# P V products of an attention group in two visits of TensorE in place of four

**Profile.** The page is one execution under the profiler, slowest core; times in us unless marked ns, Lnnn a source line. Parts: engine busy times, 40 slices in busy tenths (PEclk is TensorE's granted clock), DMA queues, the critical chain, the costliest instruction groups (busy, mean ns, idle before and its releaser), DMA issues.

```text
span 732.0 us, 12964 instructions
## 1 busy us (share of the span) xinstructions
PE 647.0 (88%) x4010; PEld 385.0 (53%) x4010; DVE 440.5 (60%) x1165; ACT 288.7 (39%) x483; POOL 342.5 (47%) x455
## 2 busy tenths in 40 slices
PE   8997999999999999997799699956999999999930
PEld 5552334444444444443235577844777777777720
DVE  3497688877888688866254766212555545555516
ACT  2413346655665466545674221101222222222215
POOL 6594223332333233322242477770666666666644
PEclk9955799999999999999698899986999999999975
DMA  6575408070626200061000134563666666666658
GB/s 222 146 179 122 154 6 208 20 244 1 220 43 173 48 4 2 4 143 37 2 2 2 53 109 151 179 203 96 97 108 112 109 110 111 109 109 110 105 106 282
DMA packets 53041, 77.63 MB, mean 106 GB/s; under 512 B 6187, under 2 KB 47827, under 8 KB 52059
## 3 DMA queue, kind: packets, MB, share of 16 engines
q1 hardware_dynamic: 37699, 56.08, 27.3%
q0 software_dynamic: 14448, 19.31, 16.0%
q10 hardware_dynamic: 832, 1.44, 0.6%
HBM read 42.68 MB, written 33.74 MB: 104 GB/s over the span
## 4 chain that ended last, share of the span: by engine, by line
PE 68%; DVE 13%; POOL 9%; issue 5%; DMA 3%; ACT 1%; SPq 0%; ACTq 0%; DVEq 0%; POOLq 0%
PE S2P L1066 13%; PE PVP L826 11%; PE S1P L801 10%; PE S1P L1079 9%; POOL expert_rows L537 9%; PE S2P L817 9%; DVE NM L1169 6%; PE S1P L804 3%; PE S2P L1011 2%; PE MIS L902 2%; PE MIS L926 2%; PE S2P L738 2%; PE MIS L1058 1%; PE PVP L1058 1%; DMA acc<-ATT,QS 1%
## 5 line engine op out<-in xcount | busy, mean ns | idle before, releaser
L1169 DVE TENSOR_REDUCE NM<-S1P 128x1 f32<-128x384 f32 (+2 forms) x352 | 203.4, 599 | 74.8 <-PE S1P L804 68.0
L638 ACT ACTIVATE ATT<-S2P 128x1024 f32<-128x1024 f32 (+1 forms) x192 | 163.8, 880 | 79.0 <-PE S2P L817 76.4
L549 POOL DMA_INDIRECT acc<-ATT,QS x79 | 123.0, 1557 | 88.9 <-DVE ATT L1434 74.0
L526 POOL COPY VC<-VA 128x8 f32<-128x8 f32 x128 | 24.7, 193 | 238.5 <-ACT ATT L638 238.3
L801 PE MATMUL S1P<-KS,QS 72*128 72x256 bf16 (+1 forms) x472 | 128.5, 318 | 8.6 <-DVE NM L1169 6.7
L817 PE MATMUL S2P<-QS,KS 75*128 75x512 bf16 (+1 forms) x352 | 105.2, 379 | 7.4 <-ACT ATT L638 7.2
L1066 PE MATMUL S2P<-W,ATT 128*128 x316 | 108.8, 467 | 0.4 <-DVE ATT L1419 0.4
L826 PE MATMUL PVP<-ATT,VC 128*32 128x512 f32 (+3 forms) x1024 | 100.3, 471 | 0.0
L801 PEld LDWEIGHTS S1P<-KS,QS 72*128 72x128 bf16 x472 | 43.4, 100 | 102.4 <-DVE NM L1169 73.5
L804 PE MATMUL S1P<-MQ,IDB 128*128 128x128 bf16 (+1 forms) x352 | 87.6, 249 | 0.0
L692 ACT ACTIVATE ATT<-S2P 128x176 f32<-128x176 f32 x79 | 25.1, 318 | 153.8 <-PE S2P L1066 153.8
(11 more groups left out here) (217 smaller groups left out, 741.6 us busy)
## 6 DMA issues: line engine op xcount, KB each, us to landing
QS<-expert_rows SPq DMA_DIRECT2D x79, 136.5 KB, 2.5
QS<-q_parts SPq DMA_DIRECT2D x21, 384.0 KB
W<-in_w SPq DMA_DIRECT2D x2, 3168.0 KB, 12.2
W<-acc SPq DMA_DIRECT2D x16, 256.0 KB, 5.6
q_parts<-W SPq DMA_DIRECT2D x12, 256.0 KB, 5.2
QS<-in_w SPq DMA_DIRECT2D x1, 2816.0 KB
expert_rows<-PADX SPq DMA_DIRECT2D x17, 136.5 KB, 2.4
k_parts<-W SPq DMA_DIRECT2D x24, 96.0 KB, 6.7
```

The lines of the kernel that those rows point to most:

```text
L549: nc.gpsimd.indirect_dma_start(acc[n % 2], bass.IndirectOffsetOnAxis(XS[n % BUFS][:, D:D + 1].bitcast(U32), 0), YS[n % 4], None, compute_o ...
L638: nc.scalar.activation(dst, src, ACT.Exp, scale=SCALE).then_inc(exp_done, 1)
L1169: nc.vector.tensor_reduce(NM[:, q, s % G * GH + h0:s % G * GH + h0 + nh], banks[i % len(banks)][:, 0:nh * w].rearrange("p (h k) -> p h k", ...
```

**Timings so far.**

- median time: 732.2 us
- profiled execution: time, span: 733.77 us, 732.0 us
- TensorE busy over the span: 647.0 us (88%)
- VectorE busy over the span: 440.5 us (60%)
- ScalarE busy over the span: 288.7 us (39%)
- GpSimd busy over the span: 342.5 us (47%)

**Reference program.**

```python
q = (x @ Wq).reshape(b, t, H, HD).transpose(0, 2, 1, 3)
k = (x @ Wk).reshape(b, t, G, HD).transpose(0, 2, 1, 3)
v = (x @ Wv).reshape(b, t, G, HD).transpose(0, 2, 1, 3)
...
scores = jnp.einsum('bhqd,bhkd->bhqk', q, k)
scores = jnp.where(causal, -jnp.inf, scores)
attn = jax.nn.softmax(scores / jnp.sqrt(jnp.float32(HD)), axis=-1)
ctx = jnp.einsum('bhqk,bhkd->bhqd', attn, v)
ctx = jnp.swapaxes(ctx, -2, -1).reshape(b, t, D)
x = _layernorm(x + ctx @ Wo)
```

**Change tried.** The product of key tile 0 moves behind the fourth pass 1 tile, next to that of key tile 1; the product of key tile 2 moves next to that of key tile 3. The pass 1 tiles and pass 2 tiles keep their order among themselves. The branch for groups without pass 1 tiles is not touched.

```diff
                     fill(0)
                     s2_tile(s, 3)
                     fill(1)
-                    pv(s, 0)
                     output(0)
                     fill(2)
                     output(1)
...
                     fill(3)
                     if max_half is not None:
                         maxima(max_half, s)
+                    pv(s, 0)
                     pv(s, 1)
                     fill(4)
                     s2_tile(s, 5)
                     fill(5)
                     ahead(0)
                     fill(6)
+                    fill(7)
                     output(2)
-                    pv(s, 2)
-                    fill(7)
                     output(3)
                     ahead(1)
                     fill(8)
+                    pv(s, 2)
                     pv(s, 3)
                     fill(9)
                     ahead(2)
```

**Estimate beforehand.** TensorE was taken to bound the kernel, busy 48.64 of 50 us, VectorE close behind. Regular groups add 6 us, groups with split maxima 4, output projection takes off 1, summed as about 10 us: 742 us, range 734 to 752.

**Outcome.** The kernel now needs 2.9% more time.

The changed kernel takes 752.68 us (median of six runs, 750.60 to 758.38) against 732.07 us before (six runs): 20.6 us more, ratio 1.0288, 95% interval 1.0266 to 1.0311. Some executions of an unchanged kernel are disturbed (747 us, and once 2175 us, beside some 733), and such slow runs are left out of every comparison here. The profiled execution is the longest of the six: 758.38 us, with a span of 756.6 us; the shortest five lie between 750.60 and 755.61 us.

A forecast was written before the change was run, and what follows sets the result against it.

The forecast's parts named there:

- 15 regular groups: Groups without split maxima or output projection: net 0.4 us more in each, 6 us in all.
- six groups in which VectorE also splits maxima: In these groups VectorE is later still, so 0.7 us more in each, 4 us in all.
- three with the output projection: In these groups the projection work covers the wait: 0.3 us less in each, 1 us in all.
- main cause: Third score tile, fill(2): waits 0.6 us until VectorE, after normalising the previous group, has reduced fill(0) and freed its bank.
- The waits: Per regular group: fill(2) waits 0.6 us for fill(0)'s bank; fill(7), right after fill(6), waits 0.3 us for fill(5)'s reduction.
- 0.27 us for each visit saved, 0.5 us a group: TensorE, two visits fewer per group: each saves about 0.15 us fixed product time plus a score tile shortened from 0.39 to 0.27.
- the four terms: For each of two visits saved: about 0.15 us fixed product time, and the following score tile at 0.27 instead of 0.39 us.

**Why the prediction was right in sign and too low.**

Forecast were 742 us (734 to 752) and slower; measured are 752.7 us, just above the range, and twice the loss: 20.6 in place of 10 us (the forecast's terms as written, 6 and 4 less 1, add up to 9). In the two profiled executions groups 1 to 25 differ by 20.7 us, and these can be set against the terms: 15 regular groups 9.7 us (forecast 6), six groups in which VectorE also splits maxima 9.7 (forecast 4), three with the output projection 1.8 less (forecast 1 less), and group 1, 3.1 us (forecast nothing).

**The main cause was named rightly.** The first P V product used to run between the second and the third score tile, while VectorE normalised the previous group and only then reduced the first score tile. These tiles share two banks of PSUM, the memory that TensorE writes, so the third needs the first one reduced. Without the product in between, TensorE waits 0.58 us for it in every regular group. With the first product's move alone the kernel took 751.8 us, practically the whole loss of 20.6 us; with the other move alone 733.4 us, no loss; and with VectorE's two reductions put ahead of the normalisation in 16 groups, both moves kept, a regular group fell from 9.61 to 9.11 us and the kernel to 746.1 us, while the same reordering without the moves changed nothing (731.6 us).

**The waits were sized about right.** Forecast were 0.6 us at the third score tile and 0.3 at the eighth; the trace has 0.58 and 0.21.

**The step that failed first: "0.27 us for each visit saved, 0.5 us a group".** A visit is a stretch in which TensorE does P V products, and the forecast took the entry and exit of two visits off each group. In a regular group TensorE's busy time fell by only 0.14 us, from 8.96 to 8.82. Of the four terms two held: each merged pair is 0.13 to 0.14 us shorter. The shorter score tile behind a visit that is gone was to give the other half, but that tile is now the one that waits, and after the wait it takes 0.39 and 0.34 us on the chain, where directly behind a visit it took 0.32 and 0.27: no gain but 0.07 us lost each. So a regular group lost 0.65 us (0.79 of waits less 0.14 saved) and not 0.4. Over 15 such groups that is 9.7 us in place of 6. The groups with the output projection became 0.6 us shorter, not the 0.3 forecast, but the saving of 0.5 us isn't seen there either: TensorE's busy time fell by 0.21 us, and the rest is less waiting, as the projection waited 0.20 us for VectorE in place of 0.80 and the eighth score tile a new 0.20. The Trainium skill says in TensorEngine Tiling (Array Packing), Key Properties, that changing the tiling mode drains TensorE; the trace agrees as far as the 0.13 to 0.14 us go by which each pair of visits in 32-column tiles became shorter by standing together, though no run tells a drain from whatever else an entry costs.

**The step that was missing: the clock, and the first groups.** The groups with split maxima were to lose 0.7 us each; at full clock they lose 0.83 to 0.85 us, as the third score tile waits 1.06 us there and the fourth 0.50, where before one wait of 0.51 us stood. But the sum took TensorE's clock as full throughout, and it gave groups 0 and 1 nothing: the groups with score tiles begin well ahead of 115 us (group 1 at 85.48 us), and the rows that the forecast read lie far behind that. In the profiled execution of the full change the granted clock is 0.87 in groups 14 and 22, which take 12.7 us, while group 18, with the same work at full clock, takes 11.09: these two alone cost 3.2 us by the clock. Group 2 takes 13.59 us at 0.87, and 12.08 at full clock where only groups 0, 1, 2 and the later ones with split maxima were changed: 1.5 us more. Group 1 takes 16.18 us at 0.79, before 13.13 at 1.00; how much of these 3.1 us is wait and how much clock isn't told apart, but its merged visit alone took 3.15 us, against 1.64 at full clock.

With the change only in groups 0, 1, 2 and the later ones with split maxima, group 1 took 14.78 us at a granted clock of 0.88, and the kernel 743.75 us, 10.5 more; only 6.7 us of that show in groups 1 to 25 of its trace, and 2.9 us behind the attention. With the change only in the other 18 groups the kernel took 740.8 us, 7.6 more, near the 8 us by which these 18 groups differ between the profiled executions before and after the full change, and the clock was full in all of them.

**What stays open.** The 4.7 us by the clock in groups 2, 14 and 22, and what it adds in group 1, are those of one profiled execution; its share of the 20.6 us in a median run isn't known, as no run held the clock fixed. Why the clock falls in some of the groups with split maxima and not in others with the same waits wasn't tried.

**What to carry to other kernels.**

A piece of work that seems to cost an entry and an exit on the busiest engine may be the cover for another engine's turn: before moving it, look what the next tile's buffer waits for, and in what order the other engine comes to it. With two buffers, taking work out from between two producers needs the consumer to be done with the first by then; if it isn't, reorder the consumer, and count the saving only where no wait takes its place. And add up separately those groups in which the consumer has extra work: they lost most here.

**What the runs showed of the hardware.**

TensorE's granted clock fell to its lower level, 0.50 (1.2 GHz), behind waits of about a microsecond or less. The timeline of the kernel with the first move alone, TensorE in group 22 (maxima):

```profile
313.77 0.39 PE L801 MATMUL S1P<-KS,QS 72*128 72x512 bf16 x1 [1.06 <-DVE NM L1169]
...
314.06 0.59 PE L817 MATMUL S2P<-QS,KS 75*128 75x512 bf16 x2
315.16 0.61 PE L801 MATMUL S1P<-KS,QS 72*128 72x512 bf16 x1 [0.51 <-DVE NM L1169]
```

After two waits of 1.06 and 0.51 us, with 0.9 us of work between them, the same product takes 0.61 in place of 0.39 us. Such waits are not enough by themselves: in group 18 of the changed kernel they were 1.06 and 0.50 us, and the clock stayed at 1.00. In group 1 of that kernel, where the two waits ahead of the fall were 0.27 and 0.56 us, the windows of 2 us from 88 us on show the clock fall, and TensorE busy almost throughout while it is low:

```profile
88.00:90.00 2.00, 1.33 (x8) 0.50 (x8) 1.97 (x6) 0.81 (x1) 0.26 (x2) 1.00 0.00 0
90.00:92.00 2.00, 1.93 (x11) 1.09 (x10) 1.19 (x3) 0.37 (x1) 0.52 (x1) 0.51 0.00 0
92.00:94.00 2.00, 2.00 (x12) 0.47 (x13) 0.85 (x2) 0.65 (x1) 0.77 (x2) 0.50 0.00 0
...
98.00:100.00 2.00, 1.66 (x10) 0.64 (x10) 2.00 (x4) 1.02 (x1) 0.24 (x1) 1.00 0.00 0
```

So the wait was paid at first as a wait, and then again in products that ran at half speed. The merged visit that came next is on the chain of waits with 3.15 us, against 1.64 at full clock:

```profile
92.45 3.15 PE PVP L826 x16
```

The Trainium skill, in TensorE: Matmul & The Clock Gate, Part 1, calls the throttled state the default, which activity releases; the trace agrees in that the clock comes back, to 1.00 from 98 us on, behind a stretch in which TensorE was busy without a break.
